# A recommendation tower: mixed embedding rows copied once and projected in plain fp32

## The diff under test

The mixed rows of both groups are copied once, by one ScalarE copy of 128 partitions, in fp32. The bias rows, which rode along in the other half of the low part, get tiles of their own (`shift_w`, `shift_m`). Each group's projection is a 64-row fp32r matmul of the bias rows and a 64-row fp32 matmul of the mixed rows; group 0 lies on partitions 0 to 63 and group 1 on 64 to 127. VectorE's `u_low` is gone. Both groups are projected together, after the second Gram product and ahead of the odd slot. The setup of the tiles is changed to match.

```diff
             def mix_features(s, n):
...
-                    pe.wait_ge(a_hi, s * 2 * STEPS + 2 * n)
-                    pe.wait_ge(d_lo_u, s * 2 * STEPS + 2 * n)
+                    pe.wait_ge(a_hi, s * STEPS + n)
...
-            def project(s, n, g):
-                pe.wait_ge(a_hi, s * 2 * STEPS + 2 * n + g + 1)
-                pe.wait_ge(d_lo_u, s * 2 * STEPS + 2 * n + g + 1)
+            def project(s, n):
+                pe.wait_ge(a_hi, s * STEPS + n + 1)
                 if after(s, n):
-                    pe.wait_ge(d_t, s * 2 * STEPS + 2 * n + g - 1)
-                pe.matmul(ps_y[g][:, :], wg_hi[:], upair[:, g, :], start=True, stop=False)
-                pe.matmul(ps_y[g][:, :], wg_lo[:], ushift[:, g, :], start=False, stop=True).then_inc(s_y, 1)
+                    pe.wait_ge(d_t, s * 2 * STEPS + 2 * n)
+                half = [slice(DS * g, DS * g + DS) for g in range(2)]
+                for g in range(2):
+                    pe.matmul(ps_y[g][:, :], shift_w[half[g], :], shift_m[half[g], :], start=True, stop=False)
+                for g in range(2):
+                    pe.matmul(ps_y[g][:, :], wg[half[g], :], u_all[half[g], :], start=False,
+                              stop=True).then_inc(s_y, 1)
...
-                    if last:
-                        project(*last, 0)
-                    run_slot(stage, SLOTS, 2 * n + 1, front, b)
-                    if last:
-                        project(*last, 1)
                     if older:
                         gram_y(*older, 1)
+                    if last:
+                        project(*last)
+                    run_slot(stage, SLOTS, 2 * n + 1, front, b)
...
-            def u_high(s, n, g):
+            def u_high(s, n):
                 act.wait_ge(s_u, s * STEPS + n + 1)
-                nc.scalar.activation(upair[0:DS, g, :], ps_u[DS * g:DS * g + DS, :], ACT.Copy)
-                nc.scalar.activation(ushift[0:DS, g, :], ps_u[DS * g:DS * g + DS, :], ACT.Copy).then_inc(a_hi, 1)
+                nc.scalar.activation(u_all[:], ps_u[:, :], ACT.Copy).then_inc(a_hi, 1)
...
-            def u_low(s, n, g):
-                dve.wait_ge(a_hi, s * 2 * STEPS + 2 * n + g + 1)
-                V.tensor_tensor(upair[DS:P, g, :], ps_u[DS * g:DS * g + DS, :],
-                                upair[0:DS, g, :].bitcast(F32), ALU.subtract).then_inc(d_lo_u, 1)
```

More of the change, by code:

```diff
@@ L205, in build @@
         gram2 = sb("gram2", [P, P])
-        wg_hi, wg_lo = sb("wg_hi", [P, E], F32R), sb("wg_lo", [P, E], F32R)
+        wg = sb("wg", [P, E])
         wsit = sb("wsit", [NF, PJ])
@@ L223, in build @@
         var_s, std_s, rstd_s = sb("var_s", [P, 8]), sb("std_s", [P, 8]), sb("rstd_s", [P, 8])
-        upair = sb("upair", [P, 2, 512], F32R)
-        ushift = sb("ushift", [P, 2, 512], F32R)
+        u_all = sb("u_all", [P, 512])
+        shift_m = sb("shift_m", [P, 512], F32R)
+        shift_w = sb("shift_w", [P, E], F32R)
         ysq = sb("ysq", [P, 2, 512])
@@ L281, in build @@
         a_early = sem("early_moved")
-        d_prod, d_var, d_rs, d_sc, d_lo_u = (sem("t_times_s"), sem("var_s_ready"), sem("rstd_s_ready"),
-                                             sem("rows_scaled"), sem("u_low"))
+        d_prod, d_var, d_rs, d_sc = (sem("t_times_s"), sem("var_s_ready"), sem("rstd_s_ready"),
+                                     sem("rows_scaled"))
         d_vy, d_ry, d_t, d_x = sem("var_y_ready"), sem("rstd_y_ready"), sem("tvec_ready"), sem("x_in_tvec")
@@ L776, in steps @@
                     if last:
-                        u_high(*last, 0)
-                        u_high(*last, 1)
+                        u_high(*last)
                     run_slot(stage, slots, 2 * n, front, b)
@@ L859, in _ @@
             V.memset(var_s[:], 0.0).then_inc(dp, 1)
[L860 to L872, removed]
+            link(V.tensor_copy(wg[:], ps_u[:, 0:P]))
+            split(link, V, shift_t[:, 0, :], shift_w[:], bsr[:], shift_t[:, 1, :], shift_t[:, 2, :],
+                  rowmask[:, 0:1], rowmask[:, 1:2])
+            link(V.tensor_copy(shift_w[:], shift_t[:, 0, :]))
+            link(V.tensor_copy(shift_t[:, 0, 0:PJ], ps_y[1][:, 0:PJ]))
+            split(link, V, shift_t[:, 0, 0:PJ], shift_m[:, 0:PJ], shift_t[:, 0, 0:PJ], shift_t[:, 1, 0:PJ],
+                  shift_t[:, 2, 0:PJ], rowmask[:, 2:3], rowmask[:, 3:4])
+            link(V.tensor_copy(shift_m[:].rearrange("p (s q) -> p s q", q=PJ),
+                               shift_t[:, 0, 0:PJ].unsqueeze(1).to_broadcast([P, BS, PJ])))
             dve.wait_ge(pp, 3)
@@ L1031, in steps @@
                     now, last = back_to(s, n), back_to(s, n - 1)
-                    if last:
-                        u_low(*last, 0)
                     run_slot(stage, slots, 2 * n, front, b)
@@ L1036, in steps @@
                         variance_s(*now)
-                    if last:
-                        u_low(*last, 1)
                     if now:
@@ L1073, in _, with split @@
             steps(SUPERS, SUPERS - 1)
-def split(link, V, tmp, dst, src, hi, lo, take_hi, take_lo):
-    link(V.tensor_copy(dst, src))
-    link(V.tensor_copy(hi, dst.bitcast(F32)))
+def split(link, V, out, rounded, src, hi, lo, take_hi, take_lo):
+    link(V.tensor_copy(rounded, src))
+    link(V.tensor_copy(hi, rounded.bitcast(F32)))
     link(V.tensor_tensor(lo, src, hi, ALU.subtract))
     link(V.tensor_scalar(hi, hi, take_hi, None, ALU.mult))
-    link(V.scalar_tensor_tensor(dst, lo, take_lo, hi, ALU.mult, ALU.add))
+    link(V.scalar_tensor_tensor(out, lo, take_lo, hi, ALU.mult, ALU.add))
 def constants():
@@ L1147 @@
     rowmask = np.zeros((P, 4), np.float32)
-    rowmask[DS:DS + 4] = [[1, 0, 1, 0], [1, 0, 0, 1], [0, 1, 1, 0], [0, 1, 0, 1]]
+    for half in range(2):
+        rowmask[DS * half:DS * half + 4] = [[1, 0, 1, 0], [1, 0, 0, 1], [0, 1, 1, 0], [0, 1, 0, 1]]
     vectors = {"gs": x["L0_rec_gs"].reshape(P, 1), "gd": x["L0_rec_gd"].reshape(P, 1),
```

## What the kernel has to compute

```python
x = layer_norm(dense_t @ Wd.T, gd, bd)
y = layer_norm(jnp.einsum('bnd,ed->bne', sparse_t, Ws), gs, bs)
y = jnp.einsum('bne,pn->bep', y, Wsi)
y = layer_norm(y, gsi, bsi)
y = jnp.swapaxes(y, 1, 2)
T = jnp.concatenate([x[:, None, :], y], axis=1)
Z = jnp.einsum('bnd,bmd->bnm', T, T)
out = layer_norm(Z[:, TRIL_I, TRIL_J] @ Wl.T, gl, bl)
...
h = jnp.concatenate([z, r_dense_t], axis=1)
h = jnp.maximum(h @ W_top1 + b_top1, 0.0)
h = jnp.maximum(h @ W_top2 + b_top2, 0.0)
y = h @ W_top3
```

## The kernel as it stood

| | before |
|---|---|
| times of three runs, us | 730.91, 736.94, 731.7 |
| span of the profiled execution, us | 732.8 |
| TensorE matmul busy | 599.6 us (82%) |
| TensorE weight load busy | 500.8 us (68%) |
| VectorE busy | 522.1 us (71%) |
| ScalarE busy | 586.3 us (80%) |
| GpSimd busy | 405.8 us (55%) |
| chain that ended last | PE 45%, ACT 33%, issue 10%, DVE 9% |

### Profiler output for the unedited kernel

The page is one execution under the profiler, slowest core; times in us unless marked ns, Lnnn a source line. Parts: engine busy times, 40 slices in busy tenths (PEclk is TensorE's granted clock), DMA queues, the critical chain, the costliest instruction groups (busy, mean ns, idle before and its releaser), DMA issues.

```text
span 732.8 us, 11627 instructions
## 1 busy us (share of the span) xinstructions
PE 599.6 (82%) x3529; PEld 500.8 (68%) x3529; DVE 522.1 (71%) x1114; ACT 586.3 (80%) x1473; POOL 405.8 (55%) x437
## 2 busy tenths in 40 slices
PE   3876756767877998998878989997878989986888
PEld 2655555746766787886766878876667778865666
DVE  3797788765868888686868888675878887771431
ACT  0589889886999889997999889896999899894313
POOL 5777777777777777776757566664756500000000
PEclk9999899997999999999999999999999999995989
DMA  6211113111212111112111111111111100000000
GB/s 203 54 27 26 25 27 98 24 28 26 53 26 56 27 26 26 26 26 56 26 40 34 22 24 23 23 24 48 25 49 23 23 0 1 1 1 0 1 1 0
DMA packets 16069, 22.93 MB, mean 31 GB/s; under 512 B 7265, under 2 KB 7905, under 8 KB 15743
## 3 DMA queue, kind: packets, MB, share of 16 engines
q0 software_dynamic: 13312, 13.66, 9.8%
q1 hardware_dynamic: 2687, 8.41, 3.5%
HBM read 22.03 MB, written 0.01 MB: 30 GB/s over the span
## 4 chain that ended last, share of the span: by engine, by line
PE 45%; ACT 33%; issue 10%; DVE 9%; DMA 1%; SPq 0%; ACTq 0%; DVEq 0%
PE ps_b L532 17%; PE ps_z L462 9%; ACT gram_all L681 7%; ACT upair L656 5%; ACT gram_early L681 5%; ACT ushift L657 4%; PE ps_u L441 4%; PE ps_t L426 3%; PE ps_y L452 3%; DVE var_y L939 3%; ACT std_y L667 2%; PE ps_y L453 2%; ACT embt L645 2%; ACT ysq L663 2%; PE ps_t L418 1%
## 5 line engine op out<-in xcount | busy, mean ns | idle before, releaser
L366 POOL DMA_INDIRECT emb<-in_table,rows_now x416 | 400.7, 963 | 174.2 <-issue 119.0
L681 ACT ACTIVATE gram_all<-ps_z 32x128 f32<-32x128 f32 x416 | 159.7, 384 | 20.0 <-PE ps_z L462 15.0
L462 PE MATMUL ps_z<-tvec 128*128 128x136 f32 x1024 | 148.2, 290 | 11.2 <-ACT gram_all L684 6.1
L462 PEld LDWEIGHTS ps_z<-tvec 128*128 128x128 f32 x1024 | 138.2, 199 | 22.0 <-issue 14.5
L912 DVE TENSOR_TENSOR upair<-ps_u,upair 64x512 fp32r<-64x512 f32 x128 | 88.2, 689 | 14.3 <-issue 6.1
L939 DVE TENSOR_REDUCE var_y<-ysq 128x16 f32<-128x512 f32 x128 | 83.3, 680 | 19.6 <-ACT ysq L663 18.6
L426 PE MATMUL ps_t<-gram,embt 128*128 128x128 f32 x416 | 63.1, 291 | 39.3 <-ACT embt L645 38.6
L452 PE MATMUL ps_y<-upair,wg_hi 128*128 128x512 f32 x128 | 62.5, 489 | 39.1 <-issue 34.9
L946 DVE TENSOR_TENSOR tvec<-ps_y,rstd_y 128x512 f32<-128x512 f32 x128 | 88.5, 692 | 4.4
L426 PEld LDWEIGHTS ps_t<-gram,embt 128*128 128x128 f32 x416 | 55.5, 198 | 48.3 <-ACT embt L645 45.2
L663 ACT ACTIVATE ysq<-ps_y 128x512 f32<-128x512 f32 x128 | 72.2, 597 | 16.3 <-PE ps_y L453 16.2
(11 more groups left out here) (159 smaller groups left out, 968.5 us busy)
## 6 DMA issues: line engine op xcount, KB each, us to landing
emb<-in_table,rows_now POOLq DMA_INDIRECT x416, 2.4
dense<-in_dense SPq DMA_DIRECT2D x8, 512.0 KB
feat<-in_Wl SPq DMA_DIRECT2D x1, 1280.0 KB, 10.3
feat<-in_W SPq DMA_DIRECT2D x1, 1280.0 KB, 5.6
zn<-in_W SPq DMA_DIRECT2D x1, 512.0 KB, 10.9
big<-in_c_big SPq DMA_DIRECT2D x1, 231.0 KB
ids<-in_ids SPq DMA_DIRECT2D x1, 208.0 KB, 2.5
inds<-in_c_inds SPq DMA_DIRECT2D x1, 170.0 KB, 6.9
```

Source lines behind the costliest of these rows:

```text
L366: nc.gpsimd.indirect_dma_start(emb[b][:, i, g, :], None, a["table"], bass.IndirectOffsetOnAxis(ap=rows_now[it][:, g, i:i + 1], axis=0),).t ...
L462: mm = pe.matmul(ps_z[:, t // 2, (t % 2) * TW:(t % 2 + 1) * TW], tv[:, 0:4 * PJ], tv, start=True, stop=True)
L681: nc.scalar.activation(dst[r, 0:PJ, :].rearrange("p q (b t) -> p b t q", b=2), src[r, :, :, PJ * j:PJ * (j + 1)], ACT.Copy)
```

## Expected

The prediction took TensorE and ScalarE to share the bound, both busy about nine tenths, TensorE in strict written order. Sum: 732 + 122 (idle) + 32 (projection) - 36 (waits given back) = 850 us; range 790 to 905 us.

## Measured

New time over old: 1.2915, so slower.

The changed kernel took 948.69 us (median of 4 runs, 944.89 to 951.95) against 733.05 us before in the same session: a ratio of 1.2915, 95% interval 1.2841 to 1.2988. It is 29% slower. The direction was forecast, the size was not: 850 us was named, with a range up to 905.

What follows compares the result with a forecast made beforehand.

Steps and rivals of the forecast that it cites:

- The direction: Whole kernel: clearly slower, about 850 us; chance 0.88 of slower by over 1%, 0.09 of faster by over 1%.
- TensorE idles through ScalarE's copies between the two Gram products: Second Gram product waits for ScalarE's five copies out of ps_z: about 1.9 us in each of 64 steps, +122 us.
- The new projection costs 32 us more: Projection, two reduced matmuls plus two fp32 ones: nearly nothing if halves overlap, else about 1.4 us; 0.5 taken, +32 us.
- 36 us come back: TensorE's waits ahead of the projections (39.1 us) and the rows' Gram turn (39.3 us) mostly go: -36 us.
- The way to the other side: ScalarE's lost copies outweigh TensorE's order; about half of ScalarE's 112 us comes through, near 680 us; faster chance 0.09.

## Review

### Why the direction was right and the size wrong

The main cause of the 215 us is where the change puts TensorE's work, not how it computes the projection. With the order alone put back the changed kernel took 726.4 us; with the order alone moved, and the old copies and reduced matmuls kept, the kernel took 933.8 us against 733.6. With no work between the two Gram products of a step, TensorE waits for ScalarE's copies there (129.4 us in all, 8.6 before), and much of what follows each wait runs at a lower clock.

- *TensorE idles through ScalarE's copies between the two Gram products, about 1.9 us in each of 64 steps, 122 us.* Right. The timeline shows 1.95 us in a step, and all such waits grew from 8.6 to 129.4 us, by 121.
- *The new projection costs 32 us more, 0.5 us a step.* About right at full clock. A step's projection, two fp32r matmuls and two fp32 ones of two parts each, took 1.28 us to the next matmul (545.45 to 546.73). With the order alone moved, the old four reduced matmuls took 1.01 us in the same place (552.95 to 553.96). The new one also starts about 0.2 us later behind the Gram product (last section), so it takes some 0.45 us more a step, an estimate of 29 us from these rows. The two halves do overlap: their parts start 3 to 4 ns apart, and the four take 0.95 us, where fp32 parts of 128 rows and 512 columns (line 400) start 0.43 us apart at full clock. The Trainium skill (TensorEngine Tiling (Array Packing), Key Properties) states that different tiles of the array can run matmuls in parallel; this trace agrees. In the old order these microseconds don't show in the time.
- *36 us come back, since ScalarE is early and TensorE's present waits go.* This step failed: about 12 us came back. The 39 us ahead of the projections did go (the profile before puts 34.9 of them down to no engine, so that ScalarE was their cause was assumed), but the wait for the rows that ScalarE copies out transposed rose from 39 to 67 us. The forecast reasoned as if ScalarE, with 1.7 us less work per step, were ahead. It is not. In the new order the copies of the first Gram product, the second Gram product, the projection, the squares, the copies of the second and then the transposed rows of the next step follow one another, in turn on ScalarE and TensorE. The chain that ended last runs through ScalarE's squares in 47 of the 64 steps; in the other 17 it stays on TensorE behind the projection, as in the step whose first Gram product began at 552.78 us. Work taken off ScalarE beside that ring doesn't shorten it: in the new order the kernel took 948.7 us with the single copy and 933.8 with the old four. With the odd slot's products alone put back between the Gram products the kernel took 832.6 us, and ScalarE waited 151.7 us for the projection before its squares. In the second block, where the slot covers most of TensorE's wait and the clock stays up, it took 173.6 us against 158.0 with the whole order back. With the projections alone put back the kernel took 793.0 us. Against 726.4 us, leaving the projections late thus cost 106 us, about half of it in the first block, whose odd slots hold little and leave the wait bare; leaving the slot late cost 67, and both together 222.
- *Not in the sum at all: TensorE's clock.* This failed as well: the forecast took the clock before as given for after. In steps that idle so, the granted clock fell from 1.00 to means of 0.68 and 0.52 in the stretches behind the wait, that is toward the 1.2 GHz level, and the second Gram product and the projection stand right there, on the chain: in 28 of the 64 steps the projection took 2.50 us in the median instead of 1.36, and in ten something between. The same 3657 matmuls were busy for 698.2 us in the new order and 617.5 in the old, 80.7 less. With extra matmuls in the place of the wait, and nothing else changed, the mean clock rose from 0.869 to 0.934 and the time fell to 911.8 us. That this fall is of the clock alone is an inference from the windows; how much of the 80.7 us lies on the path beyond the 37 us that came back was not separated.

Added up: TensorE's idle time grew by 117 us where the forecast's terms for it came to 86 (122 less 36), and its busy time by 99 us where the forecast had 32. So on TensorE the miss of 99 us is about one third waits and two thirds busy time, and most of that busy time is the lower clock. That is an account of where TensorE's time went, not of what each cause costs alone: of the clock's part only 37 us came back in the run with the extra matmuls.

The way to the other side that the forecast named, that ScalarE's lost copies would bring about 50 us, did not come about even in the old order: lighter ScalarE and VectorE and the new projection together are worth 7 us there (726.4 against 733.6). TensorE was busy for 617.5 us instead of 599.6, and ScalarE, with less to copy, waited 86.8 us for Gram products, where it waited 15.0 before.

### What to carry to other kernels

When two products share one buffer and another engine must empty it between them, the work written between the two is part of the buffering: before moving it, read in the timeline how long the emptying takes and what covers it now. Then follow the moved item's readers as well, since a later producer can lengthen the ring through the other engine even where most of the first wait is covered. And price a new idle stretch of TensorE twice: once for itself, and once for the matmuls behind it, which may run at half the clock, as all or part of the projection did in 38 of 64 steps here.

### What the runs showed of the hardware

- Idle stretches of 1.95 and 2.39 us on TensorE, one in each step of about 13 us, went before a fall of the granted clock in some steps and not in others: after an idle stretch of 1.95 us the projection took 2.41 us in one step, and after as long a one 1.29 us in the next (569.66 to 570.95). The runs don't show what decides it.
- Two fp32 matmuls on partitions 0 to 63 and 64 to 127, with results in two tiles (`ps_y[0]` and `ps_y[1]`), overlapped: four parts in 0.95 us at full clock, where parts of 128 rows start 0.43 us apart.
- Going over to 64 rows cost about 0.2 us. At full clock the first 64-row fp32r matmul started 0.21 us after the last matmul of the Gram product, a 128-row fp32r matmul in its place 0.03 us after it, and a 128-row fp32 matmul 0.12 us (medians). The Trainium skill (TensorEngine Tiling (Array Packing), Key Properties) states that a change of mode drains the engine; a delay of this size agrees with it.
